# Macaron block (MoE FFN, Mamba, MoE FFN): C's rows through DRAM, B's split shared by two chunks, z's last convolution and two shared products inside the scan

## The edit

C's rows no longer share a product and a three-part split with B: C and dt come from one product of their own (w_cd), ScalarE copies C to SBUF, SyncE writes it to DRAM, and each scan step's row of C is read back by a DMA that spreads it over the partitions. B's rows of two chunks are put side by side in one 96-row product (w_b), so that there are two splits (three VectorE operations each), not four. The decays have three PSUM banks. z's gelus for chunks 1 to 3 move from ahead of the scan to its thirteenth step, and the convolution of z's chunk 3 to TensorE's steps 0, 2, 4, 6. The shared MLP's first products of chunks 0 and 1 of the second FFN run in the scan (fc_pre), are copied to SBUF before the bias and gelu (h_pre, which lies over dt_low and c_rows), and get their gelu after it. The sends of the first FFN go chunk by chunk. The order of the pieces after the scan changes.

```diff
-        w_x4 = sb("w_x4", [P, 3 * 2 * STATES + RANK])
+        w_b = sb("w_b", [P, 2, 3 * 2 * STATES])
+        w_cd = sb("w_cd", [P, 2 * STATES + RANK])
...
-        dt_low = sb("dt_low", [RANK + 1, N])
+        h_pre = sb("h_pre", [P, EARLY, KH, CH])
+        dt_low = h_pre[0:RANK + 1, 0, :, :].rearrange("p k c -> p (k c)")
+        c_rows = h_pre[0:STATES, 1, :, :].rearrange("p k c -> p (k c)")
...
-        parts = sb("parts", [3 * 32, N], BF16)
+        parts = sb("parts", [3 * 32, NCH // 2, CH], BF16)
...
-        B_BANK, C_BANK, DECAY_BANK, SUM_BANK = (0, 1), 2, (3, 6), (4, 5)
+        B_BANK, DECAY_BANK, SUM_BANK = (0, 1), (6, 2, 3), (4, 5)
         LATE_ROUTE_BANK = 7
-        EARLY = 2
+        B_ROWS_BANK, CD_BANK, Z_BANK = 4, 5, (2, 3, 2, 7)
+        PRE_BANK = 7
...
+            def save_c(c):
+                cs = slice(c * CH, (c + 1) * CH)
+                sp.wait_ge(c_rows_ok, c + 1)
+                sp.dma_start(c_dram[:, cs], c_rows[:, cs]).then_inc(c_saved[c], 16)
+            def spread_c(c, n, s):
+                if n == 0:
+                    sp.wait_ge(c_saved[c], 16)
+                if s < 4:
+                    sp.wait_ge(max_ok, s + 1)
+                if s >= 4:
+                    sp.wait_ge(seen_ok, s - 3)
+                sp.dma_start(c_sb[:, s % 4, :], c_dram[n:n + 1, c * CH:(c + 1) * CH].to_broadcast([P, CH])).then_inc(c_in[s % 4], 16)
             ffn(0)
+            for c in range(NCH):
+                save_c(c)
+            scan_steps(spread_c)
             ffn(1)
...
+            pool.memset(w_b[:, :, :], 0.0)
+            pool.memset(w_cd[:, :], 0.0)
...
-            def send_all(two):
-                for half in range(TOPK):
-                    for q in two:
-                        for j in range(TPC):
-                            send(0, q, half * TPC + j)
+            def send_all(q):
+                for j in range(TOPK * TPC):
...
-                    pool.wait_ge(c_copied, s + 1)
+                    pool.wait_ge(c_in[s % 4], 16 * (s // 4 + 1))
...
-            send_all((0, 1))
-            send_all((2, 3))
+            for q in range(NCH):
+                send_all(q)
...
+            def shared_pre(q, ks=range(KH)):
+                for k in ks:
+                    act.wait_ge(pre_ok, q * KH + k + 1)
+                    nc.scalar.activation(h_s[:, q % 2, k, :], h_pre[:, q, k, :], ACT.Gelu_apprx_tanh,
+                                         bias=vec[:, k:k + 1]).then_inc(hs_ok, 1)
...
+                second_rows(0, 0)
                 tangent(0, 1)
-                second_rows(0, 0)
...
-                    act.wait_ge(x4_ps, c + 1)
-                    nc.scalar.activation(dt_low[0:RANK, c * CH:(c + 1) * CH], bank[4 + c % 2][96:96 + RANK, :],
+                    act.wait_ge(cd_ps, c + 1)
+                    nc.scalar.activation(dt_low[0:RANK, c * CH:(c + 1) * CH], bank[CD_BANK][2 * STATES:2 * STATES + RANK, :],
                                          ACT.Copy).then_inc(low_ok, 1)
-                def copy_high(c):
-                    nc.scalar.activation(parts[:, c * CH:(c + 1) * CH], bank[4 + c % 2][0:96, :], ACT.Copy).then_inc(hi_ok, 1)
+                def copy_c(c):
+                    nc.scalar.activation(c_rows[:, c * CH:(c + 1) * CH], bank[CD_BANK][0:STATES, :],
+                                         ACT.Copy).then_inc(c_rows_ok, 1)
+                def copy_high(pair):
+                    act.wait_ge(b_rows_ps, pair + 1)
+                    nc.scalar.activation(parts[:, pair, :], bank[B_ROWS_BANK][0:96, :], ACT.Copy).then_inc(hi_ok, 1)
...
                     act.wait_ge(z_ps, c + 1)
-                    nc.scalar.activation(z[:, chunk(c), :], bank[2 + c % 2][:, :].rearrange("p (t c) -> p t c", c=D),
+                    nc.scalar.activation(z[:, chunk(c), :], bank[Z_BANK[c]][:, :].rearrange("p (t c) -> p t c", c=D),
                                          ACT.Copy).then_inc(z_conv, 1)
...
                 act.preload_act_table_set("gelu_and_others")
+                act.wait_ge(consts, 2)
                 apply(1, 0)
...
                 copy_low(0)
-                copy_high(0)
+                copy_c(0)
                 gelu_u(1)
                 copy_low(1)
-                copy_high(1)
+                copy_c(1)
+                copy_high(0)
                 soft_abs(0)
...
                 copy_low(2)
-                copy_high(2)
+                copy_c(2)
                 soft_abs(1)
...
                 copy_low(3)
-                copy_high(3)
+                copy_c(3)
+                copy_high(1)
                 soft_exp(1)
...
                     nc.scalar.activation(sp_ln[:, c, :], sp_exp[:, c, :], ACT.Ln, bias=1.0).then_inc(ln_ok, 1)
-                act.preload_act_table_set("gelu_and_others")
-                gelu_copied_z(1)
-                gelu_z(2)
-                gelu_z(3)
+                    if c == 1:
+                        copy_z(2)
                 act.preload_act_table_set("exp_and_others")
-                act.wait_ge(z_conv, NCH)
                 act.wait_ge(a_neg_ok, 1)
...
+                def rest_of_z():
+                    act.preload_act_table_set("gelu_and_others")
+                    for q in range(1, NCH):
+                        gelu_copied_z(q)
+                    act.preload_act_table_set("exp_and_others")
+                def copy_pre(q, k):
+                    if q and k == 0:
+                        act.wait_ge(c_saved[NCH - 1], 16)
+                    act.wait_ge(pre_ps, q * KH + k + 1)
+                    nc.scalar.activation(h_pre[:, q, k, :], bank[PRE_BANK][:, :], ACT.Copy).then_inc(pre_ok, 1)
                 def late(q, at):
-                    if at == 12:
+                    if at == 13:
                         apply(2, q)
-                    if at == 14:
+                    if at == 15:
                         turn(2, q)
-                    if at == 15:
+                    if at == 16:
                         second_rows(1, q)
-                    if at == 18:
+                    if at == 19:
                         tangent(1, q)
+                    if 27 <= at < 27 + KH:
+                        copy_pre(q, at - 27)
                 def decays(c, n, s):
-                    if c and n == 3:
+                    if s == Z_STEP - 1:
+                        copy_z(3)
+                    if s == Z_STEP:
+                        rest_of_z()
+                    if c and n == 4:
                         copy_y(c - 1)
...
                         late(q, s - STATES * (q + 1))
-                    if s >= 2:
-                        act.wait_ge(scanned, s - 1)
+                    if s == 0:
+                        act.wait_ge(max_ok, 3)
+                    elif s < 3:
+                        act.wait_ge(z_conv, 3)
                     else:
-                        act.wait_ge(max_ok, NCH)
+                        act.wait_ge(scanned, s - 2)
                     if n == 0:
                         act.wait_ge(delta_pool if c else delta_ok, max(c, 1))
-                    nc.scalar.activation(bank[DECAY_BANK[s % 2]][:, :], delta[:, c, :], ACT.Exp,
+                    nc.scalar.activation(bank[DECAY_BANK[s % 3]][:, :], delta[:, c, :], ACT.Exp,
                                          scale=a_neg[:, n:n + 1]).then_inc(decay_ok, 1)
-                    act.wait_ge(c_ps, s + 1)
-                    if s >= 4:
-                        act.wait_ge(seen_ok, s - 3)
-                    nc.scalar.activation(c_sb[:, s % 4, :], bank[C_BANK][:, :], ACT.Copy).then_inc(c_copied, 1)
...
                 act.preload_act_table_set("gelu_apprx_tanh_and_others")
-                act.wait_ge(seen_ok, STEPS - 1)
-                shared(1, 0, (0,))
+                act.wait_ge(seen_ok, STEPS - STATES + 2 * KH)
+                shared_pre(0, (0, 1))
                 copy_y(3)
-                act.wait_ge(seen_ok, STEPS)
-                shared(1, 0, (1,))
+                shared_pre(0, (2, 3))
                 apply(2, 2)
-                shared(1, 0, (2,))
+                shared_pre(1, (0,))
                 turn(2, 2)
-                shared(1, 0, (3,))
+                shared_pre(1, (1,))
                 second_rows(1, 2)
                 apply(2, 3)
-                shared(1, 1, (0,))
+                tangent(1, 2)
+                shared_pre(1, (2,))
                 turn(2, 3)
-                tangent(1, 2)
-                shared(1, 1, (1,))
+                shared_pre(1, (3,))
                 second_rows(1, 3)
-                shared(1, 1, (2,))
                 tangent(1, 3)
-                shared(1, 1, (3,))
                 shared(1, 2)
...
+                for half in range(2):
+                    for part in range(3):
+                        at = part * BC + half * STATES
+                        nc.vector.tensor_copy(w_b[:, half, at:at + STATES], w_x[:, RANK:RANK + STATES])
+                nc.vector.tensor_copy(w_cd[:, 0:STATES], w_x[:, RANK + STATES:])
```

(198 more changed lines are left out.)

## The program it belongs to

```python
x = x + 0.5 * ffn(layernorm(x))       # ffn: shared MLP + top-2 of 8 experts, gated
x = x + mamba(layernorm(x))
x = x + 0.5 * ffn(layernorm(x))

# mamba
x, z = split(transpose(h @ W_in))                  # each 128 x 2048
x = gelu(depthwise_conv4(x)); z = gelu(depthwise_conv4(z))
dt, B, C = split(x^T @ W_xproj, [8, 16, 16])
delta = softplus(dt @ W_dt + b_dt)
for t in tokens:                                   # state: 128 x 16
    state = exp(delta[:, t] * A) * state + delta[:, t] * B[t] * x[:, t]
    y[:, t] = state @ C[t] + D * x[:, t]
out = concat(y, z) @ W_out
```

## Baseline

| what | value |
|---|---|
| time, median of 3 (lowest to highest) | 463.99 us (462.39 to 466.75) |
| the profiled execution | 466.98 us, its span 464.8 us |
| busy, share of the span | PE 82%, VectorE (DVE) 63%, ScalarE (ACT) 53%, GpSimd (POOL) 54% |
| DMA over the span | 45.82 MB, mean 99 GB/s |
| a load of 256 KB (xres), issue to landing | 3.6 us, median |
| scan instructions | 64, from 198.4 to 324.0 us, 1256 ns each |
| drive products | 64, 664 ns each |
| ScalarE's copies of C | 64, 594 ns each |

### Profiler output for the unedited kernel

How to read it: one execution, slowest core, us unless ns; L and a number is a source line. 1 busy time by engine, 2 the same in 40 slices (tenths; PEclk the granted TensorE clock), 3 DMA queues, 4 the chain that set the end, 5 groups by cost and what they waited for, 6 DMA issues and landing times. The chain is left out here.

```text
span 464.8 us, 8453 instructions
## 1 busy us (share of the span) xinstructions
PE 381.6 (82%) x2255; PEld 269.2 (58%) x2256; DVE 291.8 (63%) x835; ACT 247.1 (53%) x580; POOL 251.2 (54%) x257
## 2 busy tenths in 40 slices
PE   2889959999992299797978969979899799899950
PEld 2737759999991132232333423423476699899940
DVE  6558114444441968699999999999656143344424
ACT  3343526655552277976758647755634055455520
POOL 5577705555452300479866657888757144545540
PEclk9999979999997589979999986997989999999985
DMA  7713724676753200000000000000014727767807
GB/s 219 220 48 99 236 57 117 180 224 186 208 148 101 90 0 0 0 2 0 0 1 3 0 0 12 19 17 13 23 41 114 223 66 197 199 193 182 222 18 268
DMA packets 37890, 45.82 MB, mean 99 GB/s; under 512 B 6194, under 2 KB 23368, under 8 KB 37856
## 3 DMA queue, kind: packets, MB, share of 16 engines
q1 hardware_dynamic: 33168, 36.94, 28.9%
q0 software_dynamic: 4544, 8.47, 5.2%
q10 hardware_dynamic: 144, 0.00, 0.0%
HBM read 34.82 MB, written 11.49 MB: 100 GB/s over the span
## 5 line engine op out<-in xcount | busy, mean ns | idle before, releaser
L626 ACT ACTIVATE place<-bank,place 128x128 f32<-128x128 f32 x312 | 89.1, 369 | 83.8 <-PE bank L1302 83.8
L476 POOL DMA_INDIRECT back<-slot_y,slot_x x78 | 76.5, 980 | 97.8 <-DVE slot_y L980 83.0
L525 POOL TENSOR_TENSOR place<-place 128x512 f32<-128x512 f32 x64 | 80.9, 1274 | 31.4 <-DVE place L1133 30.4
L1317 PE MATMUL bank<-wproj,place 128*128 x624 | 84.0, 277 | 1.6 <-ACT place L626 1.2
L1302 PE MATMUL bank<-place 128*128 128x128 f32 x624 | 84.0, 279 | 0.0
L1133 DVE TENSOR_TENSOR_SCAN place<-bank,place 128x512 f32<-128x512 f32 x64 | 80.3, 1256 | 0.3 <-ACT bank L754 0.3
L1418 PE MATMUL bank<-place,ident 128*128 128x512 f32 x128 | 73.6, 658 | 7.3 <-POOL place L525 7.2
L1317 PEld LDWEIGHTS bank<-wproj,place 128*128 128x128 f32 x624 | 76.0, 192 | 3.9 <-issue 3.6
L458 POOL DMA_INDIRECT slots<-rows,slot x64 | 64.0, 1000 | 25.4 <-issue 16.7
L1302 PEld LDWEIGHTS bank<-place 128*128 128x128 f32 x624 | 77.4, 196 | 0.3 <-issue 0.2
L977 DVE TENSOR_TENSOR slot_y<-bank,b_out 128x128 f32<-128x128 f32 x78 | 22.7, 291 | 59.2 <-PE bank L1317 59.2
(11 more groups left out here) (147 smaller groups left out, 432.5 us busy)
## 6 DMA issues: line engine op xcount, KB each, us to landing
place<-in_L_ffn_Wfc_b_dram SPq DMA_DIRECT2D x78, 258.0 KB
slot_x<-slots SPq DMA_DIRECT2D x78, 65.0 KB
back_sb<-back SPq DMA_DIRECT2D x8, 512.0 KB, 5.5
back<-slot_y,slot_x POOLq DMA_INDIRECT x78, 3.5
slots<-pad_rows SPq DMA_DIRECT2D x16, 65.0 KB, 2.2
xres<-_attn_hidden_states_dram SPq DMA_DIRECT2D x4, 256.0 KB, 3.6
slots<-rows,slot POOLq DMA_INDIRECT x64
out_dram<-xres SPq DMA_DIRECT2D x4, 256.0 KB, 2.4
```

The lines of the kernel that those rows point to most:

```text
L476: pool.indirect_dma_start(out=back_dram[:, :], out_offset=bass.IndirectOffsetOnAxis(ap=slot_x[:, r, ID:ID + 1].bitcast(I32), axis=0), in_= ...
L525: pool.tensor_tensor(seen[:, s % 4, :], state[:, n, :], c_sb[:, s % 4, :], ALU.mult).then_inc(seen_ok, 1)
L626: ins = nc.scalar.activation(slot_h[:, r % NEAR, h, :], bank[FC_BANK[r % NEAR]][:, h * P:(h + 1) * P], ACT.Gelu_apprx_tanh, bias=slot_w[:, ...
L1317: ins = nc.tensor.matmul(bank[4 + r % NEAR][:, 0:D], slot_h[:, r % NEAR, h, :], wproj[:, bass.ds(expert * KH + h, 1), :].rearrange("p o c ...
```

## Timing with the edit

The edit cost 1.3% of the run time.

The changed kernel took 470.04 us (median of 4, 468.39 to 473.70) against 463.95 us for the kernel before: a ratio of 1.013, with a 95% interval of 1.0083 to 1.0178. It is slower by 6 us, where -4 was forecast. The profiled execution took 473.70 us, its span 471.9 us against 464.8.

The account below looks back on a forecast made before the run. VectorE was taken as busy 27.60 of 28.17 us in the scan, its work unchanged; three stretches carry the change. Terms -1.5 -1.5 +0.7 -0.3 -1.5 = -4.1 us gave 460.0 us, range 454.5 to 464.0.

Parts of the forecast that it names:

- the start of the scan: Before the scan: the 2.37 us wait for TensorE eases, ScalarE is through earlier, so the scan starts 1.5 us earlier.
- their cost at nothing: In the scan: VectorE's work unchanged; moving eight shared products ahead of the scan's end got no cost term there.
- -0.3 us for the scan: In the scan: taking C broadcasts off TensorE and their copies off ScalarE gives almost nothing, -0.3 us.
- +0.7 us for z's gelus: At the thirteenth step: two table loads and three gelus, about 4.7 us on ScalarE against some three steps' lead, +0.7 us.
- a gain of 1.5 us: After the scan: moving eight shared products and copies out clears TensorE and ScalarE; -1.5 us of it kept.
- the danger: After the scan: third chunk's ranks now stand behind fourth chunk's transposes, whose scale comes later on VectorE; no separate size.
- First sends: First front, GpSimd: sending each chunk's eight together closes the 1.83 us idle gap, -1.5 us, little lost to constants.
- The way to slower that the prediction gave: In the scan: at 100 GB/s C's broadcasts take 2.6 us each, scan transfer-bound, about 501 us; slower overall: chance 0.10.

## Afterwards

### Why the prediction was wrong

The prediction was a gain of 4.1 us, to 460.0; the change cost 6 us (470.04 us against 463.95).

The main cause: eight products of the shared MLP, of 0.9 us each, were moved from after the scan into eight of its steps, and the order of the pieces behind the scan was changed with them. With these products and that order put back, and everything else of the change kept, the kernel took 466.24 us, a ratio to the kernel before of 1.0023 (0.9996 to 1.0050) instead of 1.013 (1.0083 to 1.0178). That is 3.8 of the 6 us; in the profiles, 2.4 us of scan and 1.3 us behind it. The other 2.2 us are not clear of zero, as that interval holds 1. The products and that order alone, put into the kernel before, made it 476.53 us, 1.0264 (1.0193 to 1.0335). Two steps of the prediction failed here; a third, the start of the scan, stands further below.

- In the scan the products cost 3.0 us, and the prediction had put their cost at nothing. It counted their leaving the stage behind the scan, gave no term to their arrival in it, and had -0.3 us for the scan and +0.7 us for z's gelus. The steps without products are as long as before but for two, the fifth and the thirteenth; the steps with products lost 1.9 us in the first group of four and 1.1 us in the second. From the first to the last scan it took 128.8 us instead of 125.7, and 126.4 with the products out, where the fifth scan happened to come 0.5 us later than in the changed kernel. A step of VectorE takes 1.77 us there (drive product and scan). With a product, TensorE takes 1.93 us at the full clock from one broadcast of B to the next, so for these steps TensorE, not VectorE, sets the pace. But that is only 0.16 us a step. Most is lost at the entry (0.6 us in the first step of each group) and, in the first group, to ScalarE (0.8 us in one step). The first product waits until VectorE has finished the chunk's slots, TensorE being idle for 2.24 us; then the granted clock is 0.50, the lower of the two levels, 1.2 GHz, in the 3 us that follow. Product and state sum hold TensorE from 280.62 to 284.19 us, and only then B's next broadcast runs, for which VectorE waits 0.48 us. Two steps later VectorE waits 0.58 us for the decay: on ScalarE it stands behind the copy of a product and 1.25 us of layer norm. In the kernel before the clock was 0.50 at the same place too, and VectorE was busy 3.00 of 3.00 us. The Trainium skill, "PSUM — Partial Sum Buffer", section "Engine vs sequencer instructions", says that matrix products start and complete in program order; the trace agrees: the broadcast that VectorE waited for started at 284.19 us, behind the product and the sum.
- Behind the scan the prediction kept a gain of 1.5 us; the first slot load came 44.6 us after the last scan's start instead of 42.8, a loss of 1.8 us. The prediction gave as the danger that the third chunk's ranks "now" stand behind the fourth chunk's transposes. On TensorE they stood there before as well. What changed is VectorE's order: it now takes the third chunk's logits ahead of the fourth chunk's scale. The logits so came 2 us sooner (10.0 us behind the last scan's start instead of 12.0), the scale 0.4 us later (12.1 instead of 11.7), and the ranks, bound to the transposes and by them to the scale, came no sooner: VectorE waited 4.25 us for them instead of 2.11, and the sends began 18.4 us after the last scan's start instead of 17.8. With the ranks moved ahead of the transposes and nothing else changed they began after 14.4 us, the first slot load came 40.2 us after the last scan, and the kernel took 467.13 us (1.0070, 1.0039 to 1.0100). So the gain was there, and the order left on TensorE threw it away: against the 43.3 us of the kernel with the products put back it would have been 3.1 us, about what the products cost inside the scan. Of the 1.8 us lost, the last send accounts for 0.6 (37.8 us against 37.2); the rest lies between it and the slot load, 6.8 us instead of 5.6, and its cause is open.

Point by point, the rest:

- First sends, -1.5 us forecast: the gap of 1.83 us closed as forecast. In the profile of the changed kernel nothing came of it: the last send of that front left at 58.66 us, against 58.55, and the first slot load came at 61.12 us against 61.01, as single sends ran longer (one took 2.18 us instead of 0.96). But this is one execution, the slowest of four (473.70 us). Three of the other kernels have the same first front, and their profiles have the first slot load at 59.82, 59.18 and 59.39 us, 1.2 to 1.8 us earlier than before, while the one that keeps the old order of sends has it at 61.12. So this step of the prediction was about right. The first send left 0.2 to 0.4 us later (16.99 to 17.16 us against 16.75). The longer list of constants is not shown to be the cause, as the kernel without it also sends at 17.08.
- Start of the scan, -1.5 us forecast: it came 1.2 us later, measured from the first tap of x's convolution (31.9 us against 30.7; the kernels of this study that have this part give 31.9, and those that lack it 30.7). VectorE's wait for TensorE of 2.37 us did go. But du was ready 3.5 us later: 30.6 us after the first tap (196.72 + 0.69 - 166.77) instead of 27.1. ScalarE makes two more row copies of 0.59 us, and TensorE's product for C and dt has one PSUM bank, so that each chunk waits for both copies of the last; the last exponential ends 24.2 us after the first tap instead of 21.3. On VectorE the second shared split (190.67 to 193.09 us) now stands between that exponential, done at 190.94 us, and the fourth chunk's next operation, which starts at 193.12 us. This is read from the traces; no run undid these parts singly. The prediction named the copies and left out the serial chain that they stand in.
- z's gelus at the thirteenth step, +0.7 us forecast: one wait for the decay, in a step of 2.17 us (217.91 to 220.08 us) instead of 1.71, so 0.46 us. This step was right.
- C off TensorE and ScalarE, -0.3 us forecast: almost nothing is gained in the steps without products, as VectorE has 27.61 of 28.29 us busy, and had 27.60 of 28.17 before. The one step that is shorter is that to the fifth scan, 2.13 us instead of 2.47; it takes 2.67 us with the products put back and 1.71 in the two other kernels that have C on the DMA queue, so it shifts from execution to execution. This step was right. But C's move, with the third bank for the decays, matters for the products: without both they cost 8.8 us of scan, not 3.0.
- The way to slower that the prediction gave, a scan bound by C's transfers: it did not happen. The queue carries them at 143 to 148 GB/s in the first chunk, a row lands 3.3 us (median) after its issue and up to four may be under way, and with the products out VectorE is busy 98.96 of 99.30 us after the first chunk.

The parts in sum, from the two profiles, whose spans differ by 7.1 us: -1.0 us in the first expert stage, +1.2 ahead of the scan, +3.1 in the scan, +1.8 behind it, +2.1 in the second expert stage, and the rest within 0.2 in all. The -1.0 is scatter between executions, as the code of that stage is the same. The +2.1 can be scatter in whole or in part: the three kernels with the changed kernel's code there took 78.8, 80.7 and 81.6 us. No run here shows another cause: the first 10 us of that stage run at a clock of 0.66, against 1.00 before, after TensorE had been idle for 5.3 us instead of 2.7, but kernels with 0.66 and 0.72 there took from 78.8 to 81.6 us for the stage, so the clock alone doesn't order them.

### What to carry to other kernels

An engine with idle time in a loop's average is not free in the steps into which the work goes: find how long a step of it becomes with the new work (here 1.93 us, against 1.77 us of the engine that sets the pace), and ask what stands behind the new work when it has to wait, and at which clock it then runs: that cost more here than the step itself. Durations in a trace can overlap (here the broadcast, the product and the state sum show 0.38, 1.02 and 1.02 us and follow each other within 1.93 us), so take the time from one start to the next. When work leaves a stage, the stage gains only if the order of what stays lets the chain through: one exchange of two pieces on TensorE was worth 4 us of that stage here. And a step that one profile calls a miss may be a hit in three others of the same code: the first sends were.

### What the runs showed of the hardware

A short VectorE instruction can take as long as a GpSimd instruction beside it. Timelines of VectorE and of GpSimd in the kernel after:

```profile
275.62 1.23 DVE L971 CAST slot<-slot_f 128x8 int32<-128x8 f32 x1
```

```profile
275.56 1.26 POOL L553 TENSOR_TENSOR place<-place 128x512 f32<-128x512 f32 x1 [1.48 <-DVE place L1184]
```

The same cast takes 0.17 us at 344.94 us, when no such GpSimd instruction runs. Here both end within 0.03 us of each other. The Trainium skill, "SBUF — State Buffer", section "SBUF: two separate sides", says that VectorE and GpSimd share one pair of ports as an exclusive lock, for VectorE operations that run in a two-port mode or read two inputs from SBUF, and that whichever starts second is blocked for the whole instruction of the other. The times of this cast agree with it; which mode the cast ran in the trace does not show.

From the last send to the first slot load the second front takes longer than the first. In the first front, with the weights long there, the slot load came 2.5 us after the last send was started (61.01 - 58.55); in the second, with eight weight loads of 258 KB issued shortly before, 5.6 to 7.3 us after it, in all kernels. That the weight loads are the cause is a guess: no run took them away.
